# Down products six rounds behind the up products, casts of the 0/1 blocks in the second job, second job's tokens turned behind the first job's shares

### Which function is being tuned?

```python
x = x + 0.5 * _L0_ffn_ref(_layernorm(x, axis=-1), gate_w, w1, w2, w3, sw1, sw2, sw3)
x = x + _L0_attn_ref(_layernorm(x, axis=-1), qkv_w, qkv_b, proj_w, proj_b, rel_emb)
x = x + 0.5 * _L0_ffn_ref(_layernorm(x, axis=-1), gate_w, w1, w2, w3, sw1, sw2, sw3)
...
scores = jax.nn.softmax(xt @ gate_w.T, axis=-1)
topk_w, topk_i = jax.lax.top_k(scores, K)            # K = 2 of E = 8
comb = jnp.zeros((T, E), x.dtype).at[jnp.arange(T)[:, None], topk_i].add(topk_w)
for e in range(E):
    y = y + comb[:, e:e + 1] * (jax.nn.silu(xt @ w1[e]) * (xt @ w3[e]) @ w2[e])
return y + jax.nn.silu(x @ sw1) * (x @ sw3) @ sw2
```

### Which lines change?

DOWN_LAG goes from 5 to 6, and the ring of hidden tiles from 7 to 8 buffers. The share multiplication ("weigh") keeps its five rounds behind the up products and now stands one round ahead of its down product; "join" is listed as far behind the up products as before. The shares of job 0 are spread in rounds 6 to 9 and 10 to 13 where they were spread in 5 to 8 and 9 to 12; gating and first spread of job 1 come one round later as well. The tokens of job 1 are turned (flip) in rounds 14 and 15 where it was 12 and 13. The five steps that cast the 0/1 blocks (four casts and the scaling of wk) stood in rounds 13, 15, 17, 19 and 21, and now stand in rounds 26 to 30. The fill is listed in round 32. What is counted from the end of job 0 moves by a round with DOWN_LAG, and so does the number of rounds with one extra transpose ("warm") behind round 48, five before and six now. No arithmetic of the result changes.

```diff
--- before.py
+++ after.py
@@ -76,9 +76,9 @@
 PARTS = [(0, 1), (1, 2), (2, 4), (4, 7), (7, 10), (10, 13), (13, 16), (16, 20), (20, NU)]
 W2_PARTS = [(0, 4), (4, 10), (10, 16), (16, NU)]
 
-GATES_AT = [1, 15, 0]
-GATING_AT = [{1: (1,), 2: (2, 3, 4), 3: (5, 6)}, {16: (1, 2), 17: (3, 4), 18: (5, 6)}, {0: (1, 2, 3), 1: (4, 5, 6)}]
-SPREAD_AT = [(5, 9), (21, NU + 5), (5, 9)]
+GATES_AT = [1, 16, 0]
+GATING_AT = [{1: (1,), 2: (2, 3, 4), 3: (5, 6)}, {17: (1, 2), 18: (3, 4), 19: (5, 6)}, {0: (1, 2, 3), 1: (4, 5, 6)}]
+SPREAD_AT = [(6, 10), (22, NU + 5), (5, 9)]
 
 
 
@@ -108,7 +108,7 @@
 KEEPS = [(0, 0, NJ), (1, 0, NJ - 1), (1, NJ - 1, NJ)]
 
 
-TH_RING, G_RING, GC_RING, DOWN_LAG = 3, 7, 4, 5
+TH_RING, G_RING, GC_RING, DOWN_LAG = 3, 8, 4, 6
 
 
 LOW_BY_POOL = 4
@@ -148,12 +148,12 @@
             for group, start in enumerate(SPREAD_AT[k]):
                 if start <= i < start + 4:
                     steps.append(("spread", k, SPREAD[4 * group + i - start]))
-        for ahead in (4, 3, 0):
+        for ahead in (5, 3, 1, 0):
             if 0 <= i - DOWN_LAG + ahead < len(jobs) * NU:
                 down_j, down_u = jobs[(i - DOWN_LAG + ahead) // NU], (i - DOWN_LAG + ahead) % NU
-                if ahead == (4 if down_u > NU // 2 else 3) and len(UNITS[down_u]) > 1:
+                if ahead == (5 if down_u > NU // 2 else 3) and len(UNITS[down_u]) > 1:
                     steps.append(("join", down_j, down_u))
-                if not ahead and UNITS[down_u][0][0] != SHARED:
+                if ahead == 1 and UNITS[down_u][0][0] != SHARED:
                     steps.append(("weigh", down_j, down_u))
                 if not ahead:
                     steps.append(("down", down_j, down_u))
@@ -226,9 +226,9 @@
 
 
     put((5, ("stat", 1, 0)), (6, ("stat", 1, 1)), (7, ("variance", 1)), (10, ("rsqrt", 1)), (11, ("scale", 1)),
-        (12, ("flip", 1)), (12, ("flip_high", 1)), (13, ("flip_low", 1)), (13, ("whole", 1)),
+        (14, ("flip", 1)), (14, ("flip_high", 1)), (14, ("flip_low", 1)), (15, ("whole", 1)),
         (16, ("relr", 0)), (18, ("relr", 1)), (20, ("relr", 2)), *[(21 + i, ("relr", 3 + i)) for i in range(4)],
-        *[(13 + 2 * i, ("pick_of", i)) for i in range(NJ + 1)], (30, ("pad",)), (30, ("fill", 0)))
+        *[(NU + 2 + i, ("pick_of", i)) for i in range(NJ + 1)], (30, ("pad",)), (32, ("fill", 0)))
     end = NU + DOWN_LAG
     put((end - 1, ("drain", 0)), (end, ("back", 0)), *[(end, ("add", 0, t)) for t in AFAR + (HALO_TILE,)],
         *[(end, ("stat", 2, t)) for t in NORMS[2]], (end, ("variance", 2)), (end + 3, ("rsqrt", 2)),
```

### What does the profiler show before the change?

How to read it: one execution, slowest core, us unless ns; L and a number is a source line. 1 busy time by engine, 2 the same in 40 slices (tenths; PEclk the granted TensorE clock), 3 DMA queues, 4 the chain that set the end, 5 groups by cost and what they waited for, 6 DMA issues and landing times.

```text
span 164.5 us, 3380 instructions; the slowest of 8 cores (163.8 to 164.5 us)
## 1 busy us (share of the span) xinstructions
PE 155.8 (95%) x1109; PEld 131.6 (80%) x1109; DVE 91.2 (55%) x282; ACT 88.5 (54%) x219; POOL 84.3 (51%) x114
## 2 busy tenths in 40 slices
PE   7897999998999999999999999999999899999990
PEld 7896888786788889999996786567767798999970
DVE  2349743649999358445442459888823392333421
ACT  3375576776755245675533683546665255644420
POOL 3673679749885678535560204644410108557640
PEclk9999999999999999999999999999999999999999
DMA  3799992000000000009796999993000000000001
GB/s 93 233 286 321 349 320 90 2 2 4 0 2 0 0 4 0 0 17 408 157 311 201 273 415 236 212 271 128 0 6 0 4 0 0 2 4 0 0 0 32
DMA packets 5872, 18.02 MB, mean 110 GB/s; under 512 B 736, under 2 KB 2016, under 8 KB 5728
## 3 DMA queue, kind: packets, MB, share of 16 engines
q1 hardware_dynamic: 5856, 17.82, 34.7%
HBM read 12.31 MB, written 5.51 MB: 108 GB/s over the span
## 4 chain that ended last, share of the span: by engine, by line
PE 83%; DVE 8%; issue 2%; ACT 2%; POOL 2%; DVEq 0%
PE bank L1061 19%; PE bank L1024 10%; PE bank L1028 10%; PE bank L1025 9%; PE bank L1154 7%; PE bank L1176 4%; PE bank L1043 4%; PE bank L987 4%; PE bank L979 3%; PE bank L1120 2%; PE bank L1141 2%; DVE g L727 2%; POOL g L588 1%; PE bank L1095 1%; PE bank L1096 1%
## 5 line engine op out<-in xcount | busy, mean ns | idle before, releaser
L588 POOL TENSOR_TENSOR g<-g,weight 128x256 f32<-128x256 f32 (+1 forms) x66 | 53.8, 833 | 31.4 <-DVE g L727 19.2
L1024 PE MATMUL bank<-xhi,w_hi 128*128 128x256 f32 (+1 forms) x144 | 54.4, 378 | 1.2 <-ACT xhi L839 1.0
L860 ACT ACTIVATE th<-bank 128x256 f32<-128x256 f32 (+1 forms) x72 | 29.7, 413 | 38.9 <-PE bank L1028 37.8
L727 DVE TENSOR_TENSOR g<-th,bank 128x256 f32<-128x256 f32 (+1 forms) x66 | 29.5, 453 | 36.7 <-ACT th L860 33.7
L1061 PE MATMUL bank<-g,w 128*128 128x256 f32 (+1 forms) x144 | 46.6, 411 | 0.8 <-POOL g L588 0.8
L1028 PE MATMUL bank<-xlo,w_hi 128*128 128x256 f32 (+1 forms) x144 | 42.6, 296 | 0.0
L1025 PE MATMUL bank<-xhi,w_lo 128*128 128x256 f32 (+1 forms) x144 | 42.5, 295 | 0.0
L1024 PEld LDWEIGHTS bank<-xhi,w_hi 128*128 128x128 f32 x144 | 26.8, 186 | 6.2 <-DVE g L727 1.3
L1025 PEld LDWEIGHTS bank<-xhi,w_lo 128*128 128x128 f32 x144 | 26.9, 187 | 3.1 <-issue 0.2
L1028 PEld LDWEIGHTS bank<-xlo,w_hi 128*128 128x128 f32 x144 | 26.8, 186 | 0.3 <-DVE xlo L659 0.3
L1061 PEld LDWEIGHTS bank<-g,w 128*128 128x128 f32 x144 | 22.4, 189 | 2.6 <-POOL g L588 1.4
(11 more groups left out here) (107 smaller groups left out, 208.5 us busy)
## 6 DMA issues: line engine op xcount, KB each, us to landing
rel_rows<-band SPq DMA_DIRECT2D x8, 656.0 KB, 7.5
band<-rel_rows SPq DMA_DIRECT2D x8, 656.0 KB, 7.6
band<-w_in SPq DMA_DIRECT2D x4, 384.0 KB, 7.8
sc<-pick_in SPq DMA_DIRECT2D x1, 1024.0 KB, 14.7
w<-w_in SPq DMA_DIRECT2D x2, 384.0 KB, 10.2
band<-w_in SPq DMA_DIRECT2D x1, 512.0 KB, 10.7
w<-w_in SPq DMA_DIRECT2D x1, 512.0 KB, 12.7
band<-w_in SPq DMA_DIRECT2D x1, 448.0 KB, 11.4
```

The lines of the kernel that those rows point to most:

```text
L588: nc.gpsimd.tensor_tensor(gc[0:m, at, 0:w], g[0:m, n % G_RING, 0:w], weight[0:m, UNITS[u][0][0], 0:w], ALU.mult).then_inc(s_gc, 1)
L727: nc.vector.tensor_tensor(to, th[0:m, n % TH_RING, 0:w], h3, ALU.mult).then_inc(s_g, 1)
L860: nc.scalar.activation(th[0:m, n % TH_RING, 0:w], bank[0:m, b1, c1:c1 + w], ACT.Silu).then_inc(s_th, 1)
L1024: mm(out, hi_w[:, cols], hi_x, start=True, stop=False)
```

### How fast was the old version?

| what | value |
|---|---|
| time of the runs, median | 166.33 us (166.27 to 166.43) |
| time of the profiled execution | 166.35 us |
| its span (slowest core, of 163.8 to 164.5 us) | 164.5 us |
| TensorE busy | 155.8 us (95%) |
| VectorE busy | 91.2 us (55%) |
| ScalarE busy | 88.5 us (54%) |
| GpSimd busy | 84.3 us (51%) |
| granted clock of each core | 0.997 to 1.0 |
| TensorE share of the chain of waits | 83% |

### Did it help?

Faster: a run takes 1.2% less time than it did.

The changed kernel took 164.28 us (median of four runs, 164.1 to 164.88), the kernel before in the same comparison 166.3 us (166.27 to 166.43). The ratio is 0.9883 with a 95% interval of 0.9857 to 0.9909: 2.0 us faster, where 164.8 us had been forecast.

A forecast was written before the change was run, and what follows sets the result against it. The prediction took TensorE to bound the feed-forward jobs, with gains only from its stalls. It summed 0.4 + 0.8 + 0.3 + 0.2 - 0.2 = 1.5 us and forecast 164.8 us, range 163.5 to 166.3 us.

The forecast's parts named there:

- a gain can only come out of its stalls: Feed-forward jobs: TensorE's matmuls are the chain of waits, no product is removed, so only its few stalls can give gain.
- The wait of 1.08 us at the start: First spread waits for gating on VectorE; another unit's six up matmuls fill most of that time, 0.4 us gained.
- The weight split that the prediction named: VectorE's split of weights, 18.20 to 19.20 us; the following unit needs the low half, so part of the gain is lost.
- the down product's wait for GpSimd: A down product waits 0.82 us for GpSimd's multiplication; coming a round later, it gains 0.8 us.
- the moved casts: Four ScalarE casts of 0.62 us leave the crowded rounds of weight split, turning and gating; 0.3 us of VectorE waits saved.
- The third job: Job 2's second down product takes 0.70 us where the next takes 0.43 us; the added round gives back 0.2 us.
- The extra transpose: One more transpose in the tail, an estimated 0.1 us lost.
- the casts' new place: Rounds there are 1.32 us apart; the one with the drain overfills ScalarE, mostly hidden by the bank ring, 0.1 us lost.
- The strongest way to a slower kernel: Rounds 26 to 30: ScalarE two casts behind, TensorE waits, weight split cancels the start's gain; 167.0 us, slower given 0.11.

### Why was the prediction right in its number and wrong about the largest part?

The main cause of the 2.0 us is the later turning of the second job's tokens, with its gating moved behind it. With these two moved alone, the kernel took 165.13 us beside 166.49 us of the kernel before, 1.36 us less; with only the gating moved it took 166.34 us, no measurable difference. The turning moved without the gating was not run. Before the change, ScalarE's copy of the turned tokens waited 0.90 us for VectorE, and the cast of the last weights stood behind that copy in ScalarE's order. GpSimd waited 2.11 us for the cast and a down product on TensorE waited 0.82 us for GpSimd. With the tokens turned two rounds later the cast comes first and, in the changed kernel, GpSimd waits 0.78 us. The copy behind the cast is not enough by itself: in a kernel with the longer distance and the tokens turned only one round later the copy stood behind the cast too, but the gating, at its old place, waited 0.5 us for the copy.

The steps of the prediction, in its order:

- *TensorE bounds the jobs and a gain can only come out of its stalls.* This held: no product was removed, TensorE's busy time is 155.5 us where it was 155.8 us, and 2.14 us were gained up to the last down product of the second job.
- *The wait of 1.08 us at the start is filled by another unit's up products, and 0.4 us of it is kept.* Measured 0.49 us. Most of what was given back was a wait of 0.33 us for a bank that VectorE frees. The weight split that the prediction named took 0.16 us (the first two down products are 2.06 us apart where it was 1.90 us); it lasted only 0.55 us where it had lasted 1.00 us. With the longer distance kept and the spreads put back to their old rounds, 0.91 us were lost between the first gating product and the last down product of the second job. That is more than 0.49 us, since the wait of 1.08 us is back and the weight split, 1.00 us long again, now holds up TensorE behind it (2.31 us between the first two down products).
- *The longer distance removes the down product's wait for GpSimd, 0.8 us, and the moved casts 0.3 us of waits behind it.* This is the step that failed. The stretch that holds the wait, from the eighth to the seventeenth down product of the first job, gained 1.66 us, not 1.1 us, and mostly by another part of the change. With the distance of six, the casts and the gating at their old places and the tokens turned one round later, it gained 0.33 us: the down product did not wait any more, but the gating product waited 0.5 us for the turned tokens' copy. Turning and gating alone gained 16.77 - 15.25 - 0.21 = 1.31 us there (0.21 us is a spread that only changes stretches), and the wait was gone as well. The longer distance adds 15.25 + 0.21 - 15.11 = 0.35 us to that. What the distance would have given with the turning at its old place was not run. The casts were worth 0.0 us up to the last down product of the second job: put back alone, they left 75.53 us from the first gating product to there, where the changed kernel has 75.51 us. What moving the casts gives with the tokens turned at their old place, where one of them stood between the copy and the weight cast, was not run. The prediction read the wait's last releaser, GpSimd, and gave more room to the one who waited; it did not follow the circle back to the copy that held up the cast, and named the turned tokens nowhere as a term.
- *The third job gives back 0.2 us.* Measured 0.12 us from the last down product of the second job to TensorE's end, attention included, on a core that no transfer disturbed (73.16 us before, 73.04 us after). The third job itself, from its first up product to the end, took 31.67 us before and 31.56 us after, and the 0.70 us of its second down product are 0.43 us.
- *The extra transpose costs 0.1 us and the casts' new place 0.1 us.* The casts cost nothing in their new rounds: the stretch that holds them took 40.08 us with them and without them. The extra transpose is not visible apart from the rest; the last stretch took 41.04 - 40.08 = 0.96 us less where one set of up products of 0.97 us had left it.
- *The strongest way to a slower kernel: ScalarE falls behind by the casts and holds the drain.* It did not happen: the stretch that holds the drain and the casts took 40.08 us with the casts and without them.

So the middle stretch was undersized by 0.6 us and its cause given to the wrong parts, while each other term was within 0.1 us of what was measured. That the time still fell into the range is in part luck: the turning and the gating, which had no term, gave their gain in the same stretch in which the distance had been given 0.8 us. The working would have misled anybody who wanted to keep only the useful part of the change.

### What carries over to other kernels?

Where every engine walks one list in order, a wait on one step is a wait on all that stands behind it. Look at the releaser of a stall, then at what that engine itself had waited for, until the chain comes to a step that did not have to stand there: here turning tokens two rounds later, with the gating behind them, was worth 1.3 us, and a round more of slack for the last one in the chain another 0.35 us in the same stretch. Move what hangs on the step along with it, or the wait only changes place (0.5 us at the gating here). A longer distance between producer and consumer helped where a latency stands at the start, as the gating did here (0.5 us), and only with the spreads a round later too; with them at their old rounds 0.9 us were lost again.

### What was not expected?

**VectorE's small steps grow while GpSimd works.** Rows of the gating in the changed kernel's timeline, VectorE and GpSimd:

```profile
35.26 5.87 POOL L588 TENSOR_TENSOR g<-g,weight 128x356 f32<-128x356 f32 x6
...
40.29 1.00 DVE L689 TENSOR_TENSOR above<-gp 128x128 f32<-128x128 f32 x1
...
41.21 0.28 DVE L690 TENSOR_TENSOR level<-gp 128x128 f32<-128x128 f32 x1
...
41.71 0.96 POOL L588 TENSOR_TENSOR g<-g,weight 128x356 f32<-128x356 f32 x1 [0.57 <-PE bank L1061]
```

Two compares of one size take 1.00 us while GpSimd is at work (35.26 to 41.13 us) and 0.28 us in its pause. In the kernel before, L690 took 1.03 us inside such a run of GpSimd. So GpSimd's backlog can also hold up VectorE.

This agrees with the Trainium skill, page "SBUF — State Buffer", section "Who interferes with whom": a VectorE instruction with two SBUF inputs contends with a GpSimd instruction that reads SBUF. The section "Terms" of the same page describes a lock that is held for a whole instruction, and the extra 0.72 us is a large part of one GpSimd multiplication of about 0.96 us.

**The attention can wait for its transfers.** The scores' rows are written to memory and read back skewed. The chain of waits of the changed kernel's core 0 has these two:

```profile
89.82 11.00 DMA rel_rows<-band
...
100.88 8.20 DMA band<-rel_rows
```

and VectorE's timeline on that core:

```profile
109.09 0.50 DVE L777 CUSTOM_DVE_ANT_0 weight<-bank,band 128x328 f32<-128x328 f32 x1 [1.28 <-DMA band<-rel_rows]
```

The median of such a write was 8.4 us on the page of this kernel and 7.5 us before, that of such a read 7.3 us and 7.6 us. In this execution cores 0, 2 and 6 waited 1.28, 0.38 and 1.59 us so; in the kernel before one core waited 0.25 us. From the last down product of job 1 to TensorE's end core 0 took 159.97 - 86.05 = 73.92 us where core 3 took 73.04 us, and so it is the slowest. In the single profiled executions, all four kernels with a distance of six had such waits, on 3 (the changed kernel), 4, 6 and 6 of the 8 cores; the four with a distance of five had them on 1, 2, 0 and 0. Such waits are the likely reason why the times of three of them (166.41, 166.12 and 167.21 us) are above what their marks say; their other executions have no trace. All three ran on one chip, where the kernel with a distance of five stayed within 165.49 to 165.85 us, and the changed kernel, whose four runs stayed within 164.1 to 164.88 us, was not run beside them. Whether the longer distance brings these waits, because the first transfers stand a round later and closer to the last ones, or whether other traffic on the chip does, was not tried and stays open; so does any effect of the casts' place on them.
